# A third DMA level in the state sum of a Mamba layer, with the sums and refills in later slots

### What does this kernel compute?

```python
def _block(x, in_w, cw, cb, xp_w, dtw, dtb, a_log, dp, ow):
    xz = jnp.einsum('bld,ed->ble', x, in_w)
    xb, z = jnp.split(xz, 2, axis=-1)
...
    xb = jax.nn.silu((xc + cb[None, :, None]).transpose(0, 2, 1))
    dbc = jnp.einsum('ble,re->blr', xb, xp_w)
...
    dA = jnp.exp(delta[..., None] * -jnp.exp(a_log))
    mi = ALPHA * delta[..., None] * Bm[:, :, None, :] * xb[..., None]

    def scan_fn(carry, inp):
        h, v = carry
        dA_t, mi_t, C_t = inp
        v = BETA * v + mi_t
        h = dA_t * h + v
        y_t = jnp.einsum('ben,bn->be', h, C_t)
        return ((h, v), y_t)
...
    y = ys.transpose(1, 0, 2) + dp * xb
    y = y * jax.nn.silu(z)
    return jnp.einsum('ble,de->bld', y, ow)
```

### What was edited?

The tile is folded once more by an accumulating DMA (4 states to 2), so each sum takes two identity matmuls (`LEFT`) where it took four. The second and third DMA levels, the sums, the gates and the refills of `da` are put into other slots. Since the skip terms of channel tiles 2 and 3 now run after the next chunk's `xc` is written over their source, ScalarE keeps a copy of those two tiles in a new buffer `xk` (`keep_xc`). The buffer of zeros shrinks to one column that is broadcast.

```diff
--- before.py
+++ after.py
@@ -51,7 +51,7 @@
 U_FLOOR = 2.0 ** -80
 
 JOBS = 14
-LEFT = 4
+LEFT = 2
 
 
 P_NORM = 0
@@ -151,7 +151,8 @@
         rate = [sb(f"rate{l}", [P, ET, N]) for l in range(NL)]
         ident = sb("ident", [P, P])
         tri = sb("tri", [BT, BT])
-        zcol = sb("zcol", [P, NB * N])
+        zcol = sb("zcol", [P, 1])
+        xk = sb("xk", [P, 2, TC])
         ssq = sb("ssq", [P, TJ])
         ln_ssq = sb("ln_ssq", [P, TJ])
         rstd = sb("rstd", [P, TJ])
@@ -199,7 +200,7 @@
             "a_done", "v_done", "first_done", "add_done", "scan_done", "h_done", "p_done",
             "nsum_done", "gate_done", "out_done", "xo_loaded", "xo_done", "xo_stored", "sq_done",
             "halo_set", "padded", "skip_set", "diag_set", "waited_sp", "waited_pe",
-            "waited_pool", "quarters_added", "halves_added", "skip_done")}
+            "waited_pool", "quarters_added", "halves_added", "eighths_added", "xk_done", "skip_done")}
         cb_loaded = [sem(f"cb_loaded{b}") for b in range(NB)]
 
         block = ctx.enter_context(nc.Block())
@@ -431,8 +432,7 @@
                 if c:
                     act.wait_ge(s["dl_done"], g)
                     act.wait_ge(s["halo_set"], g)
-                from_ = zcol[:, 0:ET * (TAPS - 1)].rearrange(
-                    "p (e t) -> p e t", e=ET) if starts_layer(c) else halo[:]
+                from_ = zcol[:].rearrange("p (e t) -> p e t", e=1).broadcast_to([P, ET, TAPS - 1]) if starts_layer(c) else halo[:]
                 act.activation(xb[:, :, 0:TAPS - 1], from_, ACT.Copy).then_inc(s["halo_done"], 1)
 
             def xnT_scale(g, c):
@@ -484,8 +484,14 @@
                 q = c % 2
                 act.wait_ge(s["proj_read"], job_conv(g, c, 1) + 1)
                 if c >= 2:
-                    act.wait_ge(s["skip_done"], ET * (g - 1))
+                    act.wait_ge(s["skip_done"], ET * (g - 1) - 2)
+                    act.wait_ge(s["xk_done"], g - 1)
                 act.activation(xc[q][:], t1, ACT.Silu).then_inc(s["xc_done"], 1)
+
+            def keep_xc(g, c):
+                if c:
+                    act.wait_ge(s["skip_done"], ET * g)
+                act.activation(xk[:], xc[c % 2][:, 2:4, :], ACT.Copy).then_inc(s["xk_done"], 1)
 
             def exp_ln(g, c):
                 load_exp_ln(nc, act)
@@ -550,7 +556,7 @@
                         act.wait_ge(s["exp_done"], ET * g + et + 1)
                         act.activation(a0[et][:], da[et][:, :, :, 0], ACT.Copy).then_inc(s["a0_copied"], 1)
                         act.wait_ge(s["a0_copied"], ET * g + et + 1)
-                        act.activation(da[et][:, :, :, 0], zcol[:].rearrange("p (b n) -> p b n", b=NB),
+                        act.activation(da[et][:, :, :, 0], zcol[:].rearrange("p (b n) -> p b n", b=1).broadcast_to([P, NB, N]),
                                        ACT.Copy).then_inc(s["a_done"], 1)
                 return f
 
@@ -574,41 +580,38 @@
                 set_skip(0)
                 for f in (xnT_scale, halo_front, xb_copy(0), xb_copy(1), halo_keep, conv_out(0)):
                     f(1, 1)
-                exps(1, 0, N)(0, 0)
 
             items = [("front", conv_out(1)),
-                     ("own", exps(2, 0, 8)),
+                     ("own", exps(1, 0, N)),
                      ("own", z_silu(0)),
                      ("own", z_silu(1)),
                      ("pre", square),
+                     ("back", keep_xc),
                      ("front", xc_silu),
                      ("own", exp_ln),
-                     ("own", exps(2, 8, N)),
                      ("pre", x_norm),
+                     ("own", exps(2, 0, 8)),
                      ("front", dbc_copy),
                      ("front", softplus_in),
+                     ("own", exps(2, 8, N)),
+                     ("front", softplus_ln),
+                     ("pre", xnT_scale),
+                     ("own", exps(3, 0, 8)),
                      ("own", set_next_skip),
-                     ("own", exps(3, 0, 4)),
-                     ("front", softplus_ln),
-                     ("own", exps(3, 4, 8)),
-                     ("pre", xnT_scale),
-                     ("own", exps(3, 8, N)),
                      ("own", set_next_diag),
                      ("pre", halo_front),
                      ("pre", xb_copy(0)),
+                     ("own", exps(3, 8, N)),
+                     ("front", ut_copy(0)),
+                     ("front", ut_copy(1)),
                      ("front", exps(0, 0, 4)),
-                     ("front", ut_copy(0)),
-                     ("front", exps(0, 4, 8)),
-                     ("front", ut_copy(1)),
                      ("pre", xb_copy(1)),
                      ("pre", halo_keep),
-                     ("front", exps(0, 8, 12)),
                      ("front", ut_copy(2)),
-                     ("front", exps(0, 12, N)),
+                     ("front", exps(0, 4, 10)),
                      ("front", ut_copy(3)),
-                     ("front", exps(1, 0, 8)),
-                     ("pre", conv_out(0)),
-                     ("front", exps(1, 8, N))]
+                     ("front", exps(0, 10, N)),
+                     ("pre", conv_out(0))]
 
             def main(g, c):
                 for kind, f in items:
@@ -616,7 +619,7 @@
                         d = AHEAD[kind]
                         f(g + d, c + d)
 
-            chunks(prologue, front, main, lambda g, c: None)(act)
+            chunks(prologue, front, main, keep_xc)(act)
 
 
         @block.tensor
@@ -760,7 +763,10 @@
                         pe.wait_ge(s["gate_done"], ET * g + et)
                     if starts_layer(c):
                         pe.wait_ge(s["skip_set"], ET * (c // NC + 1))
-                    pe.matmul(pY[:, 0:TC], skip[:, et, :], xc[c % 2][:, et, :], start=True, stop=False
+                    if et >= 2:
+                        pe.wait_ge(s["xk_done"], g + 1)
+                    of = xk[:, et - 2, :] if et >= 2 else xc[c % 2][:, et, :]
+                    pe.matmul(pY[:, 0:TC], skip[:, et, :], of, start=True, stop=False
                               ).then_inc(s["skip_done"], 1)
                 return f
 
@@ -768,7 +774,7 @@
 
 
                 def f(g, c):
-                    pe.wait_ge(s["quarters_added"], 16 * (ET * g + et + 1))
+                    pe.wait_ge(s["eighths_added"], 16 * (ET * g + et + 1))
                     for n in range(LEFT):
                         mm = pe.matmul(pY[:, 0:TC], ident[:], da[et][:, :, n, :], start=False,
                                        stop=(n == LEFT - 1))
@@ -807,27 +813,27 @@
                     f(g + 1, 1)
 
             items = [(0, "front", conv(3)),
-                     (1, "back", skip_term(2)),
-                     (1, "back", n_sum(2)),
+                     (0, "back", skip_term(1)),
+                     (0, "back", n_sum(1)),
                      (2, "own", z_part(0)),
-                     (2, "back", skip_term(3)),
                      (3, "own", z_part(1)),
+                     (4, "back", skip_term(2)),
+                     (4, "back", n_sum(2)),
                      (4, "late", out_proj(0)),
                      (5, "late", out_proj(1)),
                      (5, "front", x_proj),
                      (6, "front", dt_proj),
-                     (7, "back", n_sum(3)),
                      (7, "front", b_transpose),
                      (8, "pre", x_transpose),
-                     (9, "own", skip_term(0)),
-                     (9, "own", n_sum(0)),
+                     (8, "back", skip_term(3)),
+                     (8, "back", n_sum(3)),
                      (10, "pre", x_part(0)),
                      (11, "front", u_block(0)),
                      (12, "front", u_block(1)),
-                     (12, "pre", x_part(1)),
+                     (12, "own", skip_term(0)),
+                     (12, "own", n_sum(0)),
+                     (13, "pre", x_part(1)),
                      (13, "front", u_block(2)),
-                     (13, "own", skip_term(1)),
-                     (13, "own", n_sum(1)),
                      (14, "front", u_block(3)),
                      (14, "pre", conv(0)),
                      (15, "pre", conv(1)),
@@ -843,8 +849,9 @@
                     pe.wait_ge(s["w_out_loaded"], 32)
 
             def post(g, c):
-                skip_term(2)(g, c)
-                n_sum(2)(g, c)
+                for et in (1, 2):
+                    skip_term(et)(g, c)
+                    n_sum(et)(g, c)
                 for j in range(TJ):
                     out_proj(j)(g - 1, c - 1)
                 skip_term(3)(g, c)
@@ -967,19 +974,19 @@
                 for b in range(NB):
                     moving(b)(g, c)
 
-            items = [(2, "back", gate(2)),
+            items = [(1, "back", gate(1)),
                      (3, "own", zero_carry),
+                     (5, "back", gate(2)),
                      (6, "late", residual),
```

(32 more changed lines are left out.)

### What did one profiled run look like?

One profiled execution on the slowest core, in us unless ns is written; L12 is line 12 of the kernel. 1 busy time (PEld: TensorE's weight loads), 2 busy tenths in 40 slices (PEclk: granted clock), 3 DMA queues, 4 the chain that ended last, 5 costly groups with the idle time before them and its releaser, 6 DMA issues. The chain is left out here.

```text
span 2764.3 us, 31741 instructions
## 1 busy us (share of the span) xinstructions
PE 2448.5 (89%) x8804; PEld 1518.6 (55%) x8804; DVE 2038.0 (74%) x2994; ACT 1656.7 (60%) x3798; POOL 1865.4 (67%) x949
## 2 busy tenths in 40 slices
PE   5999999999999999999999999999999875339994
PEld 3555555555555555555555555555555435326662
DVE  1888888888888888888888888888888893663212
ACT  5766666666666667676666666666666623101223
POOL 1777777777777777777777777777777770035762
PEclk8999999999999999999999999999999985559997
DMA  5566666666666767777766666676666666314555
GB/s 164 97 128 131 133 135 135 131 132 135 132 132 131 134 133 139 140 134 142 134 133 133 133 133 130 134 133 134 132 132 134 126 123 200 114 31 80 103 98 146
DMA packets 227111, 356.48 MB, mean 129 GB/s; under 512 B 14816, under 2 KB 138976, under 8 KB 226976
## 3 DMA queue, kind: packets, MB, share of 16 engines
q0 software_dynamic: 148176, 224.42, 50.1%
q1 hardware_dynamic: 77280, 130.65, 13.9%
q10 hardware_dynamic: 1584, 0.54, 0.1%
HBM read 124.36 MB, written 34.08 MB: 57 GB/s over the span
## 5 line engine op out<-in xcount | busy, mean ns | idle before, releaser
L1025 POOL TENSOR_TENSOR da<-da,cb 128x1024 f32<-128x1024 f32 x512 | 1343.4, 2624 | 309.3 <-DVE first L932 246.1
L927 DVE TENSOR_TENSOR_SCAN da<-da,pv 128x512 f32<-128x512 f32 x1024 | 1193.9, 1207 | 17.7
L751 PE MATMUL pv<-mv,ut 128*128 128x512 f32 x2048 | 1017.7, 613 | 89.2 <-DVE da L927 88.3
L546 ACT ACTIVATE da<-dl,rate 128x256 f32<-128x256 f32 x2048 | 851.5, 496 | 108.6 <-PE pY L773 104.5
L751 PEld LDWEIGHTS pv<-mv,ut 128*128 128x128 f32 x2048 | 372.6, 191 | 452.4 <-DVE da L927 236.3
L1044 POOL DMA_DIRECT2D da<-da x128 | 165.9, 1296 | 186.4 <-DMA da<-da 174.7
L773 PE MATMUL pY<-da,ident 128*128 128x256 f32 x1024 | 247.9, 386 | 23.4 <-DMA da<-da 23.4
L921 DVE TENSOR_TENSOR pv<-pv,first 128x16 f32<-128x16 f32 x512 | 90.9, 178 | 237.1 <-PE pv L751 228.1
L646 PEld LDWEIGHTS pp<-xnT,w_in 128*128 128x128 f32 x1024 | 202.1, 200 | 104.8 <-issue 77.3
L646 PE MATMUL pp<-xnT,w_in 128*128 128x256 f32 x1024 | 255.8, 395 | 4.0 <-ACT xnT L445 4.0
L672 PE MATMUL pp<-tmp,wdiag 128*128 128x256 f32 x1024 | 239.6, 382 | 0.1
(11 more groups left out here) (148 smaller groups left out, 2742.6 us busy)
## 6 DMA issues: line engine op xcount, KB each, us to landing
da<-da POOLq DMA_DIRECT2D x128, 1024.0 KB, 8.3
cb<-c_rows SPq DMA_DIRECT2D x128, 512.0 KB, 4.0
da<-da POOLq DMA_DIRECT2D x128, 512.0 KB, 5.4
xo<-seq SPq DMA_DIRECT2D x32, 256.0 KB, 2.8
seq<-xo SPq DMA_DIRECT2D x32, 256.0 KB, 3.4
w<-in_w SPq DMA_DIRECT2D x16, 512.0 KB, 5.1
x_in<-seq SPq DMA_DIRECT2D x31, 256.0 KB, 2.8
xs<-in_x SPq DMA_DIRECT2D x8, 512.0 KB, 8.4
```

What stands on the lines that cost most here:

```text
L546: ins_ = act.activation(da[et][:, :, n, :], dl[q][:, et, :].rearrange("p (b t) -> p b t", b=NB), ACT.Exp, scale=rate[c // NC][:, et, n:n + 1])
L751: mm = pe.matmul(pv[u % 2][:, h * HN:(h + 1) * HN, :], ut[q][b][:, et * P:(et + 1) * P], mv[q][b][:, h * HN:(h + 1) * HN, :], start=True, ...
L927: dve.tensor_tensor_scan(a[:, to], a[:, to], v[:, to], 0.0, ALU.mult, ALU.add).then_inc(s["scan_done"], 1)
L1025: pool.tensor_tensor(h, h, cb[:, b, :], ALU.mult).then_inc(s["p_done"], 1)
```

### How long did it take before?

| | |
|---|---|
| time, median of 3 runs | 2764.59 us (2758.76 to 2764.65) |
| the profiled execution's own time | 2766.07 us |
| its span | 2764.3 us |
| TensorE matmul busy | 2448.5 us (89%) |
| VectorE busy | 2038.0 us (74%) |
| ScalarE busy | 1656.7 us (60%) |
| GpSimd busy | 1865.4 us (67%) |
| mean granted TensorE clock | 0.943 of full |

### Did it help?

Run time stayed within half a per cent, down by 0.38%.

The changed kernel takes 2753.39 us (median of 11 runs, 2750.71 to 2756.63), the kernel before 2764.59 us (11 runs, 2757.71 to 2768.32): a ratio of 0.9962, interval 0.9953 to 0.9971. It is faster by 11 us, where 55 were forecast.

What follows compares the result with a forecast made beforehand. Within each state-space chunk VectorE and TensorE were taken to bound alternate stretches. Near 59 us saved in TensorE's stretch, less a few us for uneven slots, made 2764.6 - 55, about 2710 us, range 2672 to 2750.

Steps and rivals of the forecast that it cites:

- TensorE's saving would be about 3 us a chunk: Two identity matmuls of about 0.38 us fewer in each of four sums: 3.0 us of TensorE a chunk.
- only what leaves it pays: Only matmuls leaving the TensorE-bound stretch, slots 12 to 3, shorten the chunk; the others return nothing.
- a full VectorE sets the pace of the rest: In the chunk's other stretch VectorE, busy 25.33 of 25.86 us, sets the pace, so matmuls saved there return nothing.
- eleven matmuls in that stretch become six: Slots 12 to 3: two full sums and three skip matmuls before, two sums of three after.
- forecast gain of 1.9 us a chunk: 5 x 0.38 us from the TensorE-bound stretch, near 59 us over 31 chunks.
- the copy on ScalarE is off the path: The added ScalarE copy takes under 1 us a chunk and was counted off the path.
- four GpSimd issues and a third DMA level cost little: Four more GpSimd issues of 1.30 us, 5.2 us a chunk, and DMA transfers half the second level's size, off the path.
- The few us taken off for the uneven slots: No sums in slots 1 and 9; VectorE's two pv buffers may cause short waits, a few us in all.
- GpSimd's wait of 4.6 us for that DMA: GpSimd's first-level wait in the TensorE-bound stretch should mostly go, as the second level is issued a slot later.

### Why 11 us came and not 55

**The main cause.** A steady chunk is a loop of two parts: about 46.5 us in which TensorE's queue sets the pace, from the first `u_block` (the transpose of VectorE's `step_input`, the product of step size and input) in slot 11 through `x_proj` (the projection for the step sizes) in slot 5 of the next chunk, and about 22.5 us of serial work, from `x_proj` through the step sizes to `step_input`. In TensorE's part the change cuts 11 matmuls on `pY` only to 9, which is 0.86 us a chunk, and it adds a wait of 0.8 us for the copy into `xk`. The two cancel: that part measured 46.40 us before and 46.56 us after, the chunk 69.14 and 69.02 us. Eight matmuls were saved in all; the other six left the serial part, where TensorE has idle time.

**That TensorE's saving would be about 3 us a chunk: right, but the price of a matmul was near by luck.** The 0.38 us of the page is the duration of one record; a matmul of the sum has two records (1024 for 512 matmuls), which overlap, and costs 0.43 us in the queue (four take 1.73 us to the next instruction's start). Eight matmuls fewer are 3.4 us a chunk. TensorE's busy time fell by 101 us.

**That part of the chunk is TensorE's, and that only what leaves it pays: right. That a full VectorE sets the pace of the rest: wrong.** With the changed kernel's slots and four matmuls a sum, without the third DMA level, the kernel took 2824.6 us; with two matmuls a sum and still no third level 2746.5 us. Six of the eight matmuls between them lie in TensorE's part, and it changed by 2.58 us, which is 6 x 0.43. The rest is not the stretch in which VectorE was busy for 25.33 of 25.86 us (1004.3 to 1030.2 us): 18.6 us of that lie in TensorE's part, from 1011.6 us on. The rest is the serial chain from `x_proj` over ScalarE, GpSimd and VectorE to `step_input` (988.9 to 1011.6 us).

**That eleven matmuls in that stretch become six: wrong, and the step that failed.** The prediction let TensorE's stretch end at slot 3, and so left out the third sum, which the change puts into slot 4. In truth it runs to `x_proj` in slot 5. One sum more, three matmuls, makes nine and not six. Of the forecast gain of 1.9 us a chunk, this takes away 1.0 (0.86 is left), and it could have been read ahead: the stretch of 34.48 us in which TensorE of the kernel before was never idle begins 6.8 us before a chunk's start and ends 27.7 us after it, past `x_proj` at 21.0 us.

**That the copy on ScalarE is off the path: wrong.** It takes 0.6 us on an engine with idle time, but ScalarE works in order, and the copy stood behind `z_silu` and the squares, while TensorE needed it for the skip term in slot 4. TensorE waited 0.8 us a chunk. With the copy first in ScalarE's list the kernel took 2731.7 us, 22 us less than the changed kernel. Those 22 us are half of what was missing.

**That four GpSimd issues and a third DMA level cost little: right.** Without the third DMA level, which leaves half of the state sum out, the kernel took 2746.5 us against 2753.4, and the steady chunk was the same (69.04 against 69.02 us; the last chunk was 5 us shorter), though GpSimd was busy 150 us less on the page (1859.6 against 2009.7) and the DMA share from 600 to 1100 us was 0.71 instead of 0.84. The few us taken off for the uneven slots were not tested; VectorE's waits for `pv` between 1000 and 2000 us went from 103.5 to 95.3 us.

**What the prediction did not see: why the slots had to move at all.** Taking two matmuls each from the sums of channel tiles 1 and 2 of the kernel before, with nothing else changed, shortened TensorE's part by 1.69 us and yet gave only 15 us of the kernel (2750.0 against 2764.7), as the serial part grew by 1.33 us. GpSimd's sum of the step sizes waited in its queue behind a DMA issue that itself waited for the first level to land, and ended 12.5 us after `x_proj` where it had ended 10.7 us after it; ScalarE waited for it. The forecast had noted GpSimd's wait of 4.6 us for that DMA, rightly said that it would mostly go, and took it for idle time off the path. In the changed kernel that issue is a slot later and almost never waits (0.6 us between 1000 and 2000 us, before 74.7), and the sum ends 10.6 us after `x_proj`. So the new slots did two things: they cost 58 us at four matmuls a sum (2824.6 against 2766.3 us of the kernel before, run beside it), as 4 x 0.43 us of sums moved into TensorE's part and 0.8 us came for `xk`, 2.5 us in a steady chunk and less in those at the ends; and they freed the serial part of GpSimd's wait, so that matmuls taken out of TensorE's part now count in full.

**The serial part counts one for one.** With VectorE's correction put behind the scan of unit 8 that part grew by 2.17 us, the chunk by 2.02 us, and the kernel took 2812.1 us. I had expected the move to shorten it by 2 us; but the scan could not begin earlier, as it waited for ScalarE's refill, and the step size then met GpSimd's product and took 3.26 instead of 1.22 us.

**Where the 11 us come from.** From the first scan to the last the profiled executions take 2200.5 us before and 2192.2 us after. Of these 8.3 us the 21 steady chunks give 2.4 (0.12 us each), the ten others before the last, at the start, at the turn of the layers and near the end, give 5.6, and the last chunk 0.3. Another 7 us lie outside the scans, half of them before the first scan, which begins at 70.3 us before and 66.8 us after; over all eight traces it begins between 66.8 and 71.9 us, so that half may be chance. None of this was tested, and the traces hold one execution each.

**The clock.** TensorE's mean granted clock fell from 0.943 to 0.924 in the profiled executions. In the changed kernel TensorE stands idle for about 5 us at a stretch in the serial part of each chunk (no idle time over 3 us between 1000 and 2000 us before), and was then granted half speed, 1.2 instead of 2.4 GHz, for 4.9 us a steady chunk (1.6 us before); `pv` matmuls took up to 1223 ns there, where the median is 592. By the Trainium skill, "TensorE: Matmul & The Clock Gate", Part 1, the chip lowers the clock of an idle TensorE and raises it under work; the traces agree. In all 21 steady chunks of both kernels the half speed lies wholly in the serial part, which did not grow. It can still make TensorE late for the next part: the first `u_block` began 0.42 us after `step_input` on average in the kernel before and 0.59 us after it in the changed kernel, where it was 1.6 us if half speed had ended only 0.7 us ahead of the end of `step_input`, and 0.1 us if it had ended 3.7 us ahead. From the start of that `u_block` to the end of `x_proj` both kernels take 46.0 us. So TensorE's part is 0.2 us longer than 46.40 - 0.86 + 0.81 us for what happens at its start; the clock is a candidate for that, but no run isolates it.

### What carries over to other kernels?

Engines that work in order through lists of slots form a loop, so before a saving is priced, the loop's parts have to be bounded by the work that begins and ends them, with a timeline of the engine and not by slot numbers guessed from busy shares; then count the instructions of either list between the same two ends. A copy or an issue on an engine with idle time is still on the path if something in the loop waits for it: its place in the queue is to be priced, not its duration. Where a cut brings less than its count, look for a second path that is nearly as long, here GpSimd's wait for a DMA ahead of work that the next engine needs.

### What did the runs show of the hardware?

- VectorE operations that read two SBUF tensors block against GpSimd products, and whichever begins second waits: the step size took 3.26 us instead of 1.22 beside a product that had begun before it, and a product took 3.25 us instead of 2.36 where VectorE came first. Small operations are hit as well: the copy of 16 columns (`hlast<-da`) took 1.46 us in the changed kernel where its shortest took 0.17. The Trainium skill, "SBUF — State Buffer", section "Who interferes with whom", states that VectorE shares a port pair with GpSimd for a second SBUF input, and that the later one fully blocks; the traces agree, and the scan with its second operand in PSUM is not slowed (1194 to 1222 ns), as that section has it for operations with one SBUF input outside the two-port modes. The copy has one SBUF input as well, and ended only as GpSimd's sum did (1063.25 and 1063.20 us); whether it ran in such a mode no run here shows.
- The third accumulating DMA, of 256 KB, lands no sooner than the second, of 512 KB. From part 6 of the page of the changed kernel (count, KB, median us from issue to landing):

```profile
da<-da POOLq DMA_DIRECT2D x128, 1024.0 KB, 8.3
...
da<-da POOLq DMA_DIRECT2D x128, 512.0 KB, 6.3
da<-da POOLq DMA_DIRECT2D x128, 256.0 KB, 6.9
```

The second level landed in 5.4 us in the kernel before. What sets these times was not tested.
